# Attention A: five score banks instead of four, two side banks instead of three, side work moved by one or two blocks

## What was changed

Score blocks go round five banks by a table, so that a bank is used again four to six blocks later instead of always four. Side work has two banks: one holds x transposed, the output transposed and the v projection (in halves), and the second and fourth transposes of the parts; the other holds the q and k projection, the output projection, and the first and third transposes of the parts. The waits on each bank's last reader follow the new shares. The side work is moved by up to two blocks.

```diff
-        S = [pb(f"s{i}") for i in range(4)]
-        M = [pb(f"m{i}") for i in range(3)]
+        S = [pb(f"s{i}") for i in range(5)]
+        M = [pb(f"m{i}") for i in range(2)]
...
-        PE_OT, PE_WO, PE_XT, PE_QK, PE_V = 0, 3, 5, (11, 13), 14
-        PE_T = {6: 0, 7: 1, 9: 2, 10: 3}
-        ACT_OT, ACT_RS, ACT_XT = 0, 3, 4
-        ACT_T = {5: 0, 8: 2}
+        PE_OT, PE_WO, PE_XT, PE_QK, PE_V = 2, 4, 6, (12, 13), 14
+        PE_T = {7: 0, 8: 1, 10: 2, 11: 3}
+        ACT_OT, ACT_RS, ACT_XT = 1, 3, 5
+        ACT_T = {6: 0, 9: 2}
         DVE_INV = {3: -1, 7: 0, 11: 1, 15: 2}
-        DVE_Y, DVE_STATS, DVE_QK, DVE_V = 4, 9, 13, 15
+        DVE_Y, DVE_STATS, DVE_QK, DVE_V = 5, 10, 13, 14
         DVE_T = {8: 1, 11: 3}
...
-        T_BANK = [0, 2, 0, 1]
-        XT_BANK, QK_BANK, V_BANK, OT_BANK, WO_BANK = 1, 2, 0, 1, 1
+        T_BANK = [1, 0, 1, 0]
+        XT, OT, V = M[0][:, 0:D], M[0][:, 0:D], M[0][:, D:2 * D]
+        QK, WO = M[1][:], M[1][:, 0:D]
+
+        S_BANK = [0, 1, 2, 3, 0, 4, 1, 2, 0, 3, 4, 1, 0, 2, 3, 4]
+
+        def since(s):
+
+            return next(d for d in range(1, 17) if S_BANK[(s - d) % 16] == S_BANK[s])
...
             def transpose_x(j, p):
                 wait(pe, xn_ready, j + 1)
-                wait(pe, y_ready, j - 3)
+                if not isinstance(j, int) or j >= 2:
+                    wait(pe, t_by_dve, 2 * (j - 1))
+                    wait(pe, v_ready, j)
                 wait(pe, xn_T_ready, j)
...
             def project_qk(j, p, k):
...
-                    wait(pe, t_by_dve, 2 * (j - 1) + 1 if not isinstance(j, int) or j >= 2 else 0)
+                    wait(pe, t_by_act, 2 * j if not isinstance(j, int) or j >= 2 else 0)
                     wait(pe, qk_ready, j)
...
             def project_v(j, p):
-                wait(pe, t_by_act, 2 * j if not isinstance(j, int) or j >= 2 else 0)
+                wait(pe, t_by_dve, 2 * j if not isinstance(j, int) or j >= 2 else 0)
                 wait(pe, v_ready, j)
+                if isinstance(j, int) and j < 2:
+                    wait(pe, xn_T_ready, 2)
...
             def transpose_parts(j, p, n):
...
                 if n == 0:
+                    wait(pe, qk_ready, j + 1 + start)
+                    wait(pe, y_ready, j - 2)
+                elif n == 1:
+                    wait(pe, xn_T_ready, j + 2)
                     wait(pe, v_ready, j + 1 + start)
-                elif n == 1:
-                    wait(pe, qk_ready, j + 1 + start)
                 elif n == 2:
                     wait(pe, t_by_act, 2 * j + 1)
                 else:
-                    wait(pe, xn_T_ready, j + 2)
+                    wait(pe, t_by_dve, 2 * j + 1)
...
             def scores(i, p, g, e):
                 n = 16 * i + 4 * g + e
-                wait(pe, exp_done, n - 3)
-                nc.tensor.matmul(S[e][:], k_T[:, p, e, g * P:(g + 1) * P],
+                wait(pe, exp_done, n - since(4 * g + e) + 1)
+                nc.tensor.matmul(S[S_BANK[4 * g + e]][:], k_T[:, p, e, g * P:(g + 1) * P],
...
             def transpose_o(j, p):
                 wait(pe, out_ready, j + 1)
+                wait(pe, v_ready, min(j + 4, TILES + 2) if isinstance(j, int) else j + 4)
...
             def output(j, p):
                 wait(pe, o_T_ready, j + 1)
+                wait(pe, qk_ready, min(j + 4, TILES + 2) if isinstance(j, int) else j + 4)
```

More of the change, by code:

```diff
@@ L337, in copy_xn_T @@
                 wait(act, v_ps, j - 1)
-                nc.scalar.activation(xn_T[:, p, :, :], M[XT_BANK][:, 0:D].rearrange("p (k t) -> p k t", k=KD),
+                nc.scalar.activation(xn_T[:, p, :, :], XT.rearrange("p (k t) -> p k t", k=KD),
                                      ACT.Copy).then_inc(xn_T_ready, 1)
@@ L354, in exp @@
                 shift = neg_max[:, 4 * (g % 2) + e:4 * (g % 2) + e + 1]
-                nc.scalar.activation(e_t[:, g, e, :], S[e][:], ACT.Exp, bias=shift,
+                nc.scalar.activation(e_t[:, g, e, :], S[S_BANK[4 * g + e]][:], ACT.Exp, bias=shift,
                                      scale=-1.0, accum_out=den[:, g, e:e + 1]).then_inc(exp_done, 1)
@@ L367, in copy_o_T @@
                 wait(act, wo_ps, j)
-                nc.scalar.activation(o_T[:], M[OT_BANK][:, 0:D].rearrange("p (k t) -> p k t", k=KD), ACT.Copy)\
+                nc.scalar.activation(o_T[:], OT.rearrange("p (k t) -> p k t", k=KD), ACT.Copy)\
                     .then_inc(o_T_ready, 1)
@@ L408, in add_qk @@
                 wait(dve, parts_ready, 2 * (j - 1))
-                nc.vector.tensor_tensor(qk[:, p, :], M[QK_BANK][:], b_qkv[:, 0:2 * D], ALU.add).then_inc(qk_ready, 1)
+                nc.vector.tensor_tensor(qk[:, p, :], QK, b_qkv[:, 0:2 * D], ALU.add).then_inc(qk_ready, 1)
             def add_v(j, p):
@@ L413, in add_v @@
                 wait(dve, v_stored[p], 16 * (j // 2) if isinstance(j, int) else 8 * (j - p))
-                nc.vector.tensor_tensor(v_t[:, p, :], M[V_BANK][:, 0:D], b_qkv[:, 2 * D:3 * D], ALU.add)\
+                nc.vector.tensor_tensor(v_t[:, p, :], V, b_qkv[:, 2 * D:3 * D], ALU.add)\
                     .then_inc(v_ready, 1)
@@ L426, in maximum @@
                 wait(dve, s_done, 16 * i + 4 * g + e + 1)
-                nc.vector.tensor_reduce(neg_max[:, 4 * (g % 2) + e:4 * (g % 2) + e + 1], S[e][:], AX.X, ALU.min)\
+                nc.vector.tensor_reduce(neg_max[:, 4 * (g % 2) + e:4 * (g % 2) + e + 1], S[S_BANK[4 * g + e]][:], AX.X, ALU.min)\
                     .then_inc(max_done, 1)
@@ L437, in add_residual @@
                 wait(dve, y_stored[p], 16 * (j // 2) if isinstance(j, int) else 8 * (j - p))
-                nc.vector.tensor_tensor(y_t[:, p, :], M[WO_BANK][:, 0:D], xb[:, p, :], ALU.add).then_inc(y_ready, 1)
+                nc.vector.tensor_tensor(y_t[:, p, :], WO, xb[:, p, :], ALU.add).then_inc(y_ready, 1)
             nc.vector.memset(k_T[64:P, :, :, :].rearrange("p b e c -> p (b e c)").bitcast(F32), 0.0)\
@@ L480, in transpose_x @@
                 wait(pe, xn_ready, j + 1)
-                wait(pe, y_ready, j - 3)
+                if not isinstance(j, int) or j >= 2:
+                    wait(pe, t_by_dve, 2 * (j - 1))
+                    wait(pe, v_ready, j)
                 wait(pe, xn_T_ready, j)
                 for k in range(KD):
-                    last = nc.tensor.transpose(M[XT_BANK][:, k * P:(k + 1) * P], xn[:, p, k * P:(k + 1) * P], ident[:])
+                    last = nc.tensor.transpose(XT[:, k * P:(k + 1) * P], xn[:, p, k * P:(k + 1) * P], ident[:])
                 last.then_inc(xt_ps, 1)
@@ L490, in project_qk @@
                     wait(pe, xn_T_ready, j + 1)
-                    wait(pe, t_by_dve, 2 * (j - 1) + 1 if not isinstance(j, int) or j >= 2 else 0)
+                    wait(pe, t_by_act, 2 * j if not isinstance(j, int) or j >= 2 else 0)
                     wait(pe, qk_ready, j)
-                product = nc.tensor.matmul(M[QK_BANK][:], xn_T[:, p, k, :], w_qkv[:, k, 0:2 * D],
+                product = nc.tensor.matmul(QK, xn_T[:, p, k, :], w_qkv[:, k, 0:2 * D],
                                            start=k == 0, stop=k == KD - 1)
@@ L499, in project_v @@
             def project_v(j, p):
-                wait(pe, t_by_act, 2 * j if not isinstance(j, int) or j >= 2 else 0)
+                wait(pe, t_by_dve, 2 * j if not isinstance(j, int) or j >= 2 else 0)
                 wait(pe, v_ready, j)
+                if isinstance(j, int) and j < 2:
+                    wait(pe, xn_T_ready, 2)
                 for k in range(KD):
-                    last = nc.tensor.matmul(M[V_BANK][:, 0:D], xn_T[:, p, k, :], w_qkv[:, k, 2 * D:3 * D],
+                    last = nc.tensor.matmul(V, xn_T[:, p, k, :], w_qkv[:, k, 2 * D:3 * D],
                                             start=k == 0, stop=k == KD - 1)
@@ L544, in transpose_o @@
                 wait(pe, out_ready, j + 1)
+                wait(pe, v_ready, min(j + 4, TILES + 2) if isinstance(j, int) else j + 4)
                 if isinstance(j, int) and j >= TILES - 2:
                     wait(pe, t_by_dve, 2 * (TILES + 1))
-                    wait(pe, y_ready, j)
                 for k in range(KD):
-                    last = nc.tensor.transpose(M[OT_BANK][:, k * P:(k + 1) * P], o_t[:, p, k * P:(k + 1) * P], ident[:])
+                    last = nc.tensor.transpose(OT[:, k * P:(k + 1) * P], o_t[:, p, k * P:(k + 1) * P], ident[:])
                 last.then_inc(ot_ps, 1)
@@ L554, in output @@
                 wait(pe, o_T_ready, j + 1)
+                wait(pe, qk_ready, min(j + 4, TILES + 2) if isinstance(j, int) else j + 4)
+                if isinstance(j, int):
+                    wait(pe, y_ready, j)
                 for k in range(KD):
-                    last = nc.tensor.matmul(M[WO_BANK][:, 0:D], o_T[:, k, :], w_o[:, k, :],
+                    last = nc.tensor.matmul(WO, o_T[:, k, :], w_o[:, k, :],
                                             start=k == 0, stop=k == KD - 1)
```

## The computation

```python
Q = (layernorm(X) @ Wq + bq).reshape(N, heads, L, dh)    # N 8, heads 16, L 512, dh 16
K = (layernorm(X) @ Wk + bk).reshape(N, heads, L, dh)
V = (layernorm(X) @ Wv + bv).reshape(N, heads, L, dh)
scores = einsum('neax,nebx->neab', Q * scale, K * scale)
A = softmax(scores, axis=2)
Out = einsum('neab,neax->neax', A, V).reshape(N, L, H)
x = X + Out @ Wo + bo
```

## Where the time went without the edit

| what | value |
|---|---|
| median of 3 runs | 2674.63 us |
| the profiled execution's own time, its span | 2678.58 us, 2676.3 us |
| score blocks of attention A, first to last start | 40.1 to 548.9 us |
| 168 to 296 us: busy TensorE, VectorE, ScalarE | 116.20, 107.62, 106.17 of 128.00 us |
| granted TensorE clock there | 1.00 |
| TensorE's idle time before score blocks, 296 to 424 us | 11.5 us, put down to the exponentials |

### Profiler output for the unedited kernel

One profiled execution on the slowest core, in us unless ns is written; L12 is line 12 of the kernel. 1 busy time (PEld: TensorE's weight loads), 2 busy tenths in 40 slices (PEclk: granted clock), 3 DMA queues, 4 the chain that ended last, 5 costly groups with the idle time before them and its releaser, 6 DMA issues. The chain is left out here.

```text
span 2676.3 us, 56432 instructions
## 1 busy us (share of the span) xinstructions
PE 2425.8 (91%) x15872; PEld 1643.1 (61%) x15873; DVE 1452.7 (54%) x3325; ACT 1349.3 (50%) x2961; POOL 1052.0 (39%) x1271
## 2 busy tenths in 40 slices
PE   5989999866999999995899999999995899999998
PEld 2444444434886666663677777777772687666665
DVE  4888888864441212123688887887875543212221
ACT  3888888852222222221677777777764222222222
POOL 4555555533732232325333333333322561323232
PEclk8999999987999999997899999999997999999999
DMA  4555555564322222224211111111118232322222
GB/s 103 126 123 129 122 125 122 123 216 164 119 88 44 45 45 45 45 45 135 63 43 43 43 43 44 43 43 41 46 35 281 93 116 62 47 43 47 44 46 37
DMA packets 202975, 218.82 MB, mean 82 GB/s; under 512 B 23426, under 2 KB 182786, under 8 KB 200706
## 3 DMA queue, kind: packets, MB, share of 16 engines
q1 hardware_dynamic: 175938, 181.01, 24.9%
q0 software_dynamic: 26880, 35.80, 8.2%
HBM read 97.19 MB, written 84.94 MB: 68 GB/s over the span
## 5 line engine op out<-in xcount | busy, mean ns | idle before, releaser
L1816 ACT ACTIVATE f_gate<-f_a 128x512 f32<-128x512 f32 x208 | 124.2, 597 | 608.5 <-PE f_a L2029 448.2
L1086 DVE CUSTOM_DVE_ANT_0 ab_e_t<-ab_s,ab_toep 128x512 f32<-128x512 f32 x512 | 347.5, 689 | 132.0 <-PE ab_s L1240 124.3
L1944 DVE TENSOR_TENSOR f_hid<-f_gate,f_b 128x512 f32<-128x512 f32 x208 | 142.9, 687 | 482.5 <-PE f_b L2029 477.3
L355 ACT ACTIVATE aa_e_t<-aa_s,aa_neg_max 128x512 f32<-128x512 f32 x512 | 351.1, 706 | 75.0 <-DVE aa_neg_max L427 72.2
L996 ACT ACTIVATE ab_e_t<-ab_e_t,ab_neg_max 128x512 f32<-128x512 f32 x512 | 363.6, 721 | 27.9 <-DVE ab_neg_max L1086 27.9
L427 DVE TENSOR_REDUCE aa_neg_max<-aa_s 128x1 f32<-128x512 f32 x512 | 335.3, 685 | 53.3 <-PE aa_s L530 49.1
L1248 PE MATMUL ab_et<-ab_ident_r,ab_e_t 128*128 128x128 f32 x2048 | 319.1, 279 | 21.5 <-DVE ab_e_T L1096 19.1
L530 PE MATMUL aa_s<-aa_qk_T,aa_k_T 128*128 128x512 f32 x512 | 250.2, 522 | 50.9 <-ACT aa_e_t L355 42.0
L1248 PEld LDWEIGHTS ab_et<-ab_ident_r,ab_e_t 128*128 128x128 f32 x2048 | 230.6, 141 | 92.4 <-ACT ab_e_t L996 41.7
L922 POOL TENSOR_SCALAR ab_parts<-ab_qk 128x512 fp32r<-128x512 f32 x68 | 100.7, 1498 | 447.9 <-DVE ab_qk L1064 447.8
L2053 PE MATMUL f_y<-f_w_down,f_hid_T 128*128 x1152 | 272.7, 380 | 1.5 <-ACT f_hid_T L1822 1.5
(11 more groups left out here) (227 smaller groups left out, 4449.8 us busy)
## 6 DMA issues: line engine op xcount, KB each, us to landing
f_x_t<-slot_rows SPq DMA_DIRECT2D x144, 129.0 KB, 2.1
aa_k_T<-aa_qk_T SPq DMA_DIRECT2D x33, 512.0 KB, 4.1
ab_q_apart<-ab_q_T SPq DMA_DIRECT2D x66, 256.0 KB, 3.8
slot_rows<-aa_blank SPq DMA_DIRECT2D x64, 258.0 KB, 2.8
f_w_up<-in_L_ffn_We SPq DMA_DIRECT2D x32, 512.0 KB, 9.5
f_w_down<-in_L_ffn_We SPq DMA_DIRECT2D x16, 512.0 KB, 9.6
bias_rows<-ext_sb SPq DMA_DIRECT2D x32, 255.8 KB, 4.2
ab_toep<-bias_rows SPq DMA_DIRECT2D x8, 896.0 KB, 5.7
```

Of the source, the lines that this page charges most:

```text
L355: nc.scalar.activation(e_t[:, g, e, :], S[e][:], ACT.Exp, bias=shift, scale=-1.0, accum_out=den[:, g, e:e + 1]).then_inc(exp_done, 1)
L1086: nc.vector.tensor_tensor_reduce(out=e_t[:, s % 8, :], in0=S[(k * 16 + s) % 3][:], in1=toep[:, s, at:at + SEQ], scale=1.0, scalar=3.0e38, ...
```

## A guess before measuring

The prediction took attention A's loop through block 0's scores, VectorE's queue and the k_T move as the bound. A move 0.5 us later in about 31 turns adds 15.5 us, giving 2690 us, 8 times in 10 between 2667 and 2701.

## On the chip

Change in run time: +1.3%.

The changed kernel takes 2708.7 us (median of 4 runs, 2703.49 to 2711.48) against 2672.51 us (2669.54 to 2676.88) for the kernel before, run beside it: ratio 1.0132, 95% interval 1.0109 to 1.0155. It is 36 us slower. The profiled execution took 2703.49 us, its span is 2701.3 us.

The account below looks back on a forecast made before the run.

Parts of the forecast that it names:

- the loop through the DMA sets the period: Attention A: block 0's scores, VectorE's queue to the fourth parts copy, then the k_T move make one turn, 11.7 + 4.25 us.
- the fifth bank is worth next to nothing: Attention A, TensorE: removing the 0.44 us wait for an exponential shortens the loop by at most 0.18 us.
- the second parts transpose would wait for the copy of x: Attention A, TensorE: sharing a bank with normalised x, it needs ScalarE's copy, one exponential of 0.66 us later.
- how much the output projection delays that copy: Attention A, ScalarE: the later projection may delay the row sums' copy, adding another 0.1 to 0.2 us.
- block 10's minimum would stay where it was: Attention A, VectorE: the minimum stays near 416.5 us, though the second parts copy starts 0.3 to 0.5 us later.
- The sum: Attention A: fourth parts copy and move come 0.3 to 0.8 us later; 0.5 us in about 31 turns, +15.5 us.
- the first term: Attention A, ScalarE: the copy of x moves behind block 5, one exponential of 0.66 us later.
- The way to the other side: Attention A: an early copy of x spares VectorE's idle time; turn 0.3 us shorter, 2665 us; faster had chance 0.18.

## Afterwards

### Why the direction was right and the size was wrong

The forecast was slower by 15.5 us, 2690 us, with a range that ended at 2701; measured were 2708.7 us.

**The main cause.** A step of attention A is a loop whose slowest member is not an engine but a way through several: the first score block; the queues of TensorE, ScalarE and VectorE up to VectorE's last copy of the transposed q and k parts; the DMA that moves k (4.1 us); the next first block. Before the change one turn took 15.97 us, after it 17.09 us, with the move as long as before; 1.12 us in 31 turns are 35 us, and 36.2 us were measured. What grew is the way from the first block to VectorE's last parts copy, from 10.97 to 12.18 us, and two things made it grow:

- VectorE takes the minimum of block 10 0.54 us later. The second parts transpose now shares its PSUM bank with the transposed x and stands on TensorE until ScalarE has copied that out, and the moved side work makes this copy start 1.19 us later (7.45 instead of 6.26 us after the first block). Blocks 9 and 10 stand behind that transpose.
- The layernorm statistics (0.66 us on VectorE) now stand behind that minimum and ahead of the last parts copy. Before, they ran in a gap while VectorE waited for block 10.

The new banks and waits with the old places took 2685.68 us (11.5 us more than before): block 10's minimum was 0.36 us late, the statistics cost nothing. The new places with the old banks took 2686.03 us (11.8 us more): block 10's minimum was 0.19 us early, the statistics cost their 0.66. Together the minimum is 0.54 us late, and not 0.17 as the two would add up to, because only there the later copy meets the new wait. This share is 0.26 us a turn, some 8 us; the difference of the times, 36.2 against 23.3, puts it at 13 with an uncertainty of several us.

**That the loop through the DMA sets the period: right.** I had read it from the kernel before, where the wait was labelled with ScalarE, from the issue at 418.49 us and 4.1 us of landing. After the change the wait carries the DMA's name, 33 times and 36.6 us in all, and every change of the way in front of the move reached the total: with 0.37, 0.39 and 0.45 us taken out of a turn by putting back one piece of side work each, the kernel got 14, 13 and 14 us faster (differences of the excess over before, 36.2 less 21.9, 23.3 and 22.5; the intervals of these times are several us wide, and the turns are the sharper measure).

The Trainium skill (Perfetto Trace Analysis, "Optimization Strategy") advises to find the gaps on the most contended engine and what semaphore ends them, and says that a gap repeating for a stretch can mean too few buffers. TensorE, the busiest, had such a gap, 0.44 us before block 9, shown as ended by the exponential that frees a score bank. The trace agrees that it was a buffer wait, but the rows of before allow at most 0.18 us a turn for filling it, VectorE's idle time before block 10. No run fills it and changes nothing else: with the new banks and the old places it was gone, but TensorE stood 0.49 us for the copy of x instead, and the kernel was 11.5 us slower.

**That the fifth bank is worth next to nothing: right for the changed kernel.** I had allowed it at most 0.18 us a turn. With the side work and its banks as changed, but scores in four banks again, the kernel took 2711.28 us, ratio 1.0135 against 1.0132 with five, and a turn took 17.10 against 17.09 us. Block 9, which had waited for a bank, starts 8.29 us after the first block in the changed kernel instead of 7.37, held by the transpose in front of it, so four banks are enough there. What a fifth bank would be worth beside three side banks no run shows; PSUM has no ninth bank for it.

**That the second parts transpose would wait for the copy of x: right; how much the output projection delays that copy: this is the step that failed.** For the copy of x I had added one exponential (0.66 us) and only 0.1 to 0.2 us for the later output projection, and so had it end 7.4 to 7.6 us after the first block; it ended at 7.84. The second term measured 0.53 us: the projection waits for a copy that now stands behind the second exponential, so it starts 0.68 us later, the row sums behind it 0.45 us later, and ScalarE, which works in order, holds the copy of the row sums and with it every later exponential by 0.53 us. With the output projection alone put back at its old places the copy of x ended at 7.41 us, as forecast, and the kernel took 2695.5 us. So this term is worth 0.45 us a turn, 14 of the 21 us by which the forecast was short.

**That block 10's minimum would stay where it was: wrong, from the same step.** In the changed kernel it came 0.54 us later. With the output projection put back it was only 0.11 us late (9.79 against 9.68 us after the first block), so with the copy of x as I had it the statement would have held. The move of the third parts transpose from ahead of block 10 to behind it helps: block 9 came 0.92 us late, block 10 0.51. One step between was too small even so: I had VectorE's second parts copy only 0.3 to 0.5 us later than its 414.37, that is at 414.7 to 414.9, behind a copy of x that ends at 414.2 to 414.4. In the changed kernel 0.75 us lie between the two, because the transpose has to run in between, and VectorE's copy came 1.02 us later.

**The sum was too small by its own terms.** The statistics that no longer fill VectorE's gap, 0.72 us in the forecast and 0.66 us measured, would alone have given 0.66 us a turn and 20 us in 31 turns, but the sum was made with 0.5 us out of a range of 0.3 to 0.8. With the output projection put back, where the first term was as forecast, the last parts copy came 0.77 us later than before the change and the kernel took 22.5 us more, not 15.5. That is the other third of the miss. In the changed kernel 0.54 us of block 10's minimum and 0.66 us of the statistics make 1.20 of the 1.21 us. With the statistics alone put back the kernel took 2696.07 us: they fill the 0.35 us for which VectorE waited for the late block 10, and no more.

**The way to the other side** was that an early copy of x would let VectorE lose its idle time, 2665 us. With the new banks and the old places the copy started as early as before, 6.25 us after the first block, and the kernel was still 11.5 us slower.

**A wait that I did not see.** The q and k projection now shares its bank with the third parts transpose, which ScalarE copies. With the copy of x alone put back, the kernel took 2697.49 us and not the 2690 that the shorter wait promised; the projection then stood for 0.71 us until that copy was out, and the row sums behind the next block 1 started 0.32 us later after their block 0. In the changed kernel this second wait is mostly hidden behind the first (0.21 us before the projection). That it took the missing time is read from the trace; no run took this wait away.

The half-bank layout saves none of these waits. The Trainium skill (PSUM — Partial Sum Buffer, "PSUM bank collisions raise a hardware error") says that two engines on one bank and quadrant collide even in different columns, so that the v projection in the upper half must be kept apart from the users of the lower half as if they shared it all. The kernel's waits are written so; no run here shows what a collision does.

### What to carry to other kernels

In a loop with one long hand-over (here a DMA of 4.1 us) look first for the turn: the distance between two issues of the same transfer, and what each engine's queue does between the landing and the next issue. Work that fills a gap of the engine on that way is free, and moving it one place later can make it cost its full length, as the 0.66 us of statistics did with the new places alone. Moved work and a new wait can cost more together (36 us, 1.12 us a turn) than apart (23 us, 0.86 us a turn). When a forecast is summed up, check that the sum isn't smaller than one of its own terms. A PSUM bank shared between engines' copies ties their queues together, so find which copy each transpose or product will stand waiting for before giving a bank to whoever shows the larger gap.

### What the runs showed of the hardware that I had not expected

Nothing new of the engines: the move of k_T took 4.1 us in all eight kernels, and the costs of the single operations that were compared stayed (0.69 and 0.68 us for an exponential, 0.66 us for a parts copy on VectorE). Unexpected was only how little of a small delay is lost in in-order queues: 0.68 us at TensorE's output projection were still 0.53 us at ScalarE's later exponentials.
